# First attention of a two-layer cross-attention kernel: the transposed row maxima are loaded through SyncE's queue instead of GpSimd's

## The edit

`load_max` moves unaltered from GpSimd's program to SyncE's. In each iteration SyncE now waits for and loads the second half of batch `b` first, then does `load_q` and `stack_k_high` as before, and then waits for and loads the first half of batch `b + 1`. GpSimd keeps all else in its order. A queue issues in program order, so a wait in it also holds what stands behind it.

```diff
@@ SyncE
+            def load_max(b, half):
+                sp.wait_ge(mt_ready, 2 * b + half + 1)
+                for r in two:
+                    dst = qs[b // 2 % 2][96 + r:97 + r, half * PAIRS:(half + 1) * PAIRS, b % 2 * S:b % 2 * S + S]
+                    sp.dma_start(dst.bitcast(F32), mt[half][r * PAIRS:(r + 1) * PAIRS, :].bitcast(F32)
+                                   ).then_inc(m_loaded[half], 16)
...
             for b in range(-2, NB):
+                if exists(b):
+                    load_max(b, 1)
                 if b % 2 == 0 and b >= 0 and exists(b + 2):
                     load_q((b + 2) // 2)
                 if exists(b + 2):
                     stack_k_high(b + 2)
+                if exists(b + 1):
+                    load_max(b + 1, 0)
@@ GpSimd
-            def load_max(b, half):
-                pool.wait_ge(mt_ready, 2 * b + half + 1)
...
-                if exists(b):
-                    load_max(b, 1)
                 if exists(b - 1):
...
                     stack_k_low(b + 2)
                 if exists(b + 3):
                     split_ctx(b + 3)
-                if exists(b + 1):
-                    load_max(b + 1, 0)
```

## The computation

```python
x = x + _L0_xattn_ref(_layernorm(x), ctx_1024, ctx_1024, Wq, bq, Wk, bk, Wv, bv, Wo, bo)   # x: 32 x 100 x 256
...
q = _split_heads(Q @ Wq.T + bq)          # 16 heads of 16
k = _split_heads(K @ Wk.T + bk)
v = _split_heads(V @ Wv.T + bv)
scores = jnp.einsum('bhqd,bhkd->bhqk', q, k) * scale
attn = jax.nn.softmax(scores, axis=-1)
ctx = jnp.einsum('bhqk,bhkd->bhqd', attn, v)
...
return ctx @ Wo.T + bo
```

## Baseline

| What | Before |
| --- | --- |
| Device time, median of 3 runs | 2548.35 us (2540.1 to 2554.29) |
| Profiled execution: its time, its span | 2548.24 us, 2546.2 us |
| TensorE busy, share of the span | 2310.2 us, 91% |
| TensorE busy from 192 to 255 us, granted clock | 61.38 of 63.00 us, 1.00 |
| Loads of the maxima (`a_qs<-a_mt`, GpSimd's queue) | 128 DMAs, 3.1 KB each; median 2.1 us from issue to landing |
| Stacking of upper keys (`a_ks<-a_kt_s`, SyncE's queue) | 256 DMAs, 90.2 KB each; median 2.9 us from issue to landing |
| Loads of queries (`a_qs<-q_parts`, SyncE's queue) | 96 DMAs, 100.0 KB each; median 5.0 us from issue to landing |

### Its profile

The page is one execution under the profiler, slowest core; times in us unless marked ns, Lnnn a source line. Parts: engine busy times, 40 slices in busy tenths (PEclk is TensorE's granted clock), DMA queues, the critical chain, the costliest instruction groups (busy, mean ns, idle before and its releaser), DMA issues. The chain is left out here.

```text
span 2546.2 us, 52390 instructions
## 1 busy us (share of the span) xinstructions
PE 2310.2 (91%) x18157; PEld 2090.7 (82%) x18157; DVE 1631.2 (64%) x3971; ACT 1170.8 (46%) x2328; POOL 1199.1 (47%) x1175
## 2 busy tenths in 40 slices
PE   3699999997359995999999999679999999999999
PEld 2488888886359994888888888679999999999998
DVE  5366767676648883777777776665555555555555
ACT  1255555554247772655655565323333333333332
POOL 4244445443520004888888877424343333434343
PEclk9699999998579998999999999789999999999999
DMA  4455555552246653333333332000000000000001
GB/s 134 124 114 116 118 115 125 118 111 103 78 158 237 238 202 100 83 83 82 80 82 83 81 78 66 12 19 20 12 19 12 12 19 12 19 12 19 12 12 52
DMA packets 140219, 201.84 MB, mean 79 GB/s; under 512 B 43850, under 2 KB 121362, under 8 KB 134418
## 3 DMA queue, kind: packets, MB, share of 16 engines
q1 hardware_dynamic: 120530, 163.72, 24.0%
q0 software_dynamic: 19520, 35.91, 5.3%
HBM read 106.49 MB, written 23.59 MB: 51 GB/s over the span
## 5 line engine op out<-in xcount | busy, mean ns | idle before, releaser
L2028 POOL TENSOR_TENSOR e_hid_s<-e_hid,e_hid_s 128x512 fp32r<-128x512 f32 (+1 forms) x231 | 271.5, 1175 | 548.1 <-ACT e_hid_s L2087 548.1
L2056 DVE TENSOR_TENSOR e_hid<-e_sg,e_ps_u 128x512 f32<-128x512 f32 (+1 forms) x231 | 145.6, 630 | 379.8 <-ACT e_sg L2080 320.5
L884 POOL TENSOR_SCALAR a_prob<-a_prob,a_row_inv 100x361 f32<-100x361 f32 x256 | 306.3, 1199 | 104.8 <-DVE a_row_inv L933 97.1
L2040 DVE SCALAR_TENSOR_TENSOR all_acc<-e_ps_d,e_wt,all_acc 128x256 f32<-128x256 f32 x825 | 343.0, 475 | 1.1 <-PE e_ps_d L61 1.1
L353 DVE TENSOR_REDUCE a_neg_max<-a_ps_e 100x1 f32<-100x361 f32 x512 | 249.0, 528 | 132.4 <-PE a_ps_e L566 128.3
L2087 ACT CAST e_hid_s<-e_hid 128x512 fp32r<-128x512 f32 (+1 forms) x231 | 132.9, 575 | 339.3 <-DVE e_hid L2056 225.4
L61 PE MATMUL a_ps_x<-a_ctx_s,a_wk_s 128*128 128x362 f32 x1152 | 244.0, 349 | 26.3 <-DMA all_lower<-in_lower 18.8
L2080 ACT ACTIVATE e_sg<-e_ps_g 128x512 f32<-128x512 f32 (+1 forms) x231 | 127.7, 553 | 241.0 <-PE e_ps_g L61 241.0
L61 PEld LDWEIGHTS a_ps_x<-a_ctx_s,a_wk_s 128*128 128x128 f32 x1152 | 197.5, 197 | 36.6 <-issue 20.5
L925 DVE TENSOR_REDUCE a_neg_max<-a_ps_s 100x1 f32<-100x361 f32 x256 | 135.6, 530 | 140.1 <-PE a_ps_s L1119 137.3
L61 PE MATMUL a_ps_x<-a_wv_s,a_ctx_s 128*128 128x512 f32 (+3 forms) x960 | 216.5, 361 | 4.2 <-DVE a_kl L986 1.3
(11 more groups left out here) (228 smaller groups left out, 5023.5 us busy)
## 6 DMA issues: line engine op xcount, KB each, us to landing
w_w<-in_w SPq DMA_DIRECT2D x40, 1024.0 KB, 6.6
a_ks<-a_kl SPq DMA_DIRECT2D x256, 90.5 KB, 2.1
a_ks<-a_kt_s SPq DMA_DIRECT2D x256, 90.2 KB, 2.9
a_ctx<-in_ctx POOLq DMA_DIRECT2D x32, 361.0 KB, 4.6
a_ks<-a_kt_s POOLq DMA_DIRECT2D x128, 90.2 KB, 3.1
a_ctx<-in_ctx SPq DMA_DIRECT2D x32, 361.0 KB, 3.5
a_qs<-q_parts SPq DMA_DIRECT2D x96, 100.0 KB, 5.0
fe_w<-in_we SPq DMA_DIRECT2D x17, 384.0 KB, 3.0
```

The source lines that it names most:

```text
L884: nc.gpsimd.tensor_scalar(prob[n % 6][:, 0:NK], prob[n % 6][:, 0:NK], row_inv[:, b % 2, h:h + 1], None, ALU.mult).then_inc(n_ready, 1)
L2028: nc.gpsimd.tensor_tensor(hid_s[q][1][:, 0:cols], hid[q][:, 0:cols], hid_s[q][0][:, 0:cols].bitcast(F32), ALU.subtract).then_inc(hid_low, 1)
L2040: nc.vector.scalar_tensor_tensor(acc[:, t, :], ps_d[k][:, 0:D], wt[p][:, t:t + 1], acc[:, t, :], ALU.mult, ALU.add).then_inc(acc_ready, 1)
L2056: nc.vector.tensor_tensor(hid[q][:, 0:cols], sg[q][:, 0:cols], ps_u[q][:, 0:cols], ALU.mult).then_inc(hid_ready, 1)
```

## Expected

The prediction took TensorE to bound the first attention; waits of 1.2 us per batch against 0.5 us, over 31 batches, add about 22 us, giving 2569 us, range 2538 to 2598 us.

## On the chip

The kernel now needs 2.7% more time.

The kernel takes 2613.88 us (median of 4 runs, 2606.17 to 2615.9) against 2544.22 us before in the same session: a ratio of 1.0268, with a 95% interval from 1.0242 to 1.0293. It is slower by 69.7 us, and the prediction had 22. The profiled executions differ by 67.4 us in span (2613.6 and 2546.2 us), and all of it lies in the first attention, whose last score matmul starts at 673.0 us in place of 605.7.

The account below looks back on a forecast made before the run.

Parts of the forecast that it names:

- TensorE sets the pace, and these waits were the only sizeable ones: First attention, 192 to 255 us: TensorE busy 61.38 of 63.00 us; its only sizeable wait there is for maxima, 15.0 us.
- The other half of the maxima and GpSimd's freed time: First attention: copies of the second half, which has spare time, and time freed on GpSimd; both claimed off the path.
- The order in the queue makes the first half late: SyncE's queue, each iteration: loads stand behind eight stackings, so issue is about 1.8 us late, against 0.9 us on GpSimd.
- Half a microsecond for the second issue and 2.5 us to land: First half's loads on SyncE: with the late issue 4.8 us against 3.6 us available, a wait of some 1.2 us per batch.
- 15 us and a little clock: First attention: the most that better loads can give back, from TensorE's 17 score stops for the maxima, 15.0 us in all.
- The way to a gain, about 2535 us in place of 2548 if SyncE's loads land quickly: GpSimd at times issues 3.8 us after its copy; quick SyncE loads would remove most of 15 us; faster by over 0.5%: 0.17.
- the sum of 22 us: First attention: 1.2 us wait per batch against 0.5 us today, so 0.7 us times 31 batches, about 22 us more.

## Afterwards

### Why the prediction was right in its direction and wrong in its size

The main cause of the 69.7 us: the first half of the row maxima (`load_max(b + 1, 0)`: ScalarE copies them to `mt`, two loads of 3.1 KB bring them into the stacked queries, and the scores of the next batch wait for them) is issued and landed behind the eight stackings of keys (`stack_k_high`, 90.2 KB each) in SyncE's queue. TensorE's waits for the maxima grew from 15.0 to 59.9 us, and its matmuls became slower by 27.6 us. With that half alone moved to SyncE the kernel took 2613.64 us, as much as the 2613.88 us of the whole change. With the eight stackings taken out of that queue, to GpSimd's, and the half left in it, TensorE's waits for the maxima fell from 61.6 to 2.6 us and the kernel took 2554.76 us; with the half on ScalarE's queue, where nothing stands ahead of it, and the stackings where they were, it took 2533.53 us, with 4.0 us of these waits.

Point by point:

- **TensorE sets the pace, and these waits were the only sizeable ones.** It held. The other half of the maxima and GpSimd's freed time were said to lie off the path. In the changed kernel no wait for the second half was found, and GpSimd's busy time fell from 1199.1 to 1132.2 us with nothing gained. One side effect was missed: SyncE's wait for the second half holds the queries back until just before the stackings. With the second half alone moved, the kernel took 2568.92 us, 25 us more than before; beside the first half's loss this added nothing.
- **The order in the queue makes the first half late.** It held. From ScalarE's copy to the issue, 1.8 us were forecast and 1.4 us measured (median over the waits), against 1.0 us on GpSimd.
- **Half a microsecond for the second issue and 2.5 us to land.** This is the term that was sized too small. From the first issue to the scores it took 4.2 us, not 3.0, so from copy to scores 5.5 us, not 4.8; the waits came to 59.9 us, where the sum had 1.2 x 31, or 37 us. The 2.5 us had been taken from between the median of all 128 small loads, on GpSimd's queue (2.1 us to land), and that of the stackings (2.9 us), for loads that go out while the stackings ahead of them are still in flight. Within the changed kernel the two halves are their own control: same queue, same size, but the second half has nothing large ahead of it. From the packet records of the trace (the 400-byte packets that carry the maxima), the last packet of the second half ended 2.0 us after its copy, that of the first half 4.6 us after (medians of 32 batches). With no stackings ahead of it, on SyncE's queue without them or on ScalarE's, the first half's last packet ended 2.5 us after its copy. So the stackings cost the load about 2.1 us: 1.2 us of that by the issue (over all 32 batches), the rest on the way. In the changed kernel the packets of the stackings ran on for 2.1 us after the load was issued, and the load was through 3.3 us after its issue; in ScalarE's queue it was through after 2.5 us, although the stackings ran on for 2.7 us (medians).
- **The clock was left out of the sum.** "15 us and a little clock" was said of the gain, and the loss of 22 us had no clock in it. The granted clock fell from 1.00 to 0.92 in the stretch from 192 to 255 us; of its two levels, 2.4 and 1.2 GHz, the lower one shows behind a wait of 2.88 us, where three score matmuls took 0.96 us, while behind a wait of 1.08 us in the kernel before they took 0.59 us. The busy time of TensorE rose by 27.6 us for the same matmuls, more than the whole predicted loss. In the trace's record of the clock, the loop of the first attention spends 79 us at the lower level, in 18 stretches, against 17 us in 4 stretches before the change, and each of them begins within 1.7 us of the end of a wait for the maxima, before it or behind it. Not every wait had such a stretch: there were 29 waits, and behind some of 2 us the clock stayed up. With the waits gone, with the first half alone moved to ScalarE's queue, there was one such stretch of 3.4 us, and the busy time was 2300.6 us, less than before the change. So the waits brought the slower matmuls, though what decides it for a single wait is not shown.
- **The way to a gain, about 2535 us in place of 2548 if SyncE's loads land quickly.** They didn't, behind the stackings. With the stackings moved to GpSimd's queue they did, with 2.6 us of waits, but there was no gain: 24.1 us of waits came up in the matmuls that read the keys, and the time was 2554.76 us. The size fits the loads in ScalarE's queue, which the prediction had not in mind: 2533.53 us, 10.5 us below the kernel before beside it.

So the sum of 22 us should have read about 45 us of waits and 28 us of slower matmuls.

The Trainium skill, page "DMA: Bandwidth & Descriptors", section "Queues, rings and completion order", says that each DMA engine takes turns between the queues that have work for it, while inside one queue descriptors are taken in order. The runs agree: behind the stackings in one queue the waits were 61.6 us, and in a queue beside theirs 4.0 us. The same page's section "Issuing engines are not separate DMA queues" says that issuing from several engines saves only the sequencer's time to issue, which is usually small beside the DMA itself. Here the eight stackings took 5.2 to 5.9 us to issue in the changed kernel, and the small load itself landed in 2.1 us (median) on GpSimd's queue, so for a load that stands behind them this time is not small; nor was it all that another queue saved, as the load was through 2.5 us after its issue in place of 3.3.

### What to carry to other kernels

A small load that the critical engine waits for belongs in a queue in which nothing large is issued just before it becomes ready; look at what that queue is issuing at the moment of need, not at how busy its engine is. Price its landing from loads with the same neighbours in the same queue, not from a median over all loads of the tile. Where TensorE would wait longer in each round, add a term for the clock: here 45 us of new waits came with 28 us of slower matmuls.

### What the runs showed of the hardware that was not expected

- From 192 to 255 us three waits of 1.3 to 2.4 us came with a mean granted clock of 0.92 in place of 1.00, although TensorE was busy for 56.59 of the 63.00 us.
- SyncE took longer than GpSimd to issue the same small load: a median of 634 ns against 527 ns. With nothing large ahead of it the second half was no quicker on SyncE either: its last packet ended 2.05 us after the copy, against 1.97 us on GpSimd's queue.
- Moving large transfers that TensorE was not waiting for can slow a small one in another queue: with the queries held back until just before the stackings, the first half, on GpSimd's queue in both kernels, made TensorE wait 30.7 us in place of 15.0, and about 26 us of that fell in the batches in which the two ran together, against 8 us before.
